# Reordering the start-up of a fused attention and mixture-of-experts kernel

**Profiler page.** The page is one execution under the profiler, slowest core; times in us unless marked ns, Lnnn a source line. Parts: engine busy times, 40 slices in busy tenths (PEclk is TensorE's granted clock), DMA queues, the critical chain, the costliest instruction groups (busy, mean ns, idle before and its releaser), DMA issues.

```text
span 854.8 us, 14519 instructions
## 1 busy us (share of the span) xinstructions
PE 812.8 (95%) x4760; PEld 470.1 (55%) x4760; DVE 587.3 (69%) x1371; ACT 488.1 (57%) x1099; POOL 341.5 (40%) x538
## 2 busy tenths in 40 slices
PE   7899999999999999999999988999998999999994
PEld 2233333434434334334334322599987999999993
DVE  2888888788888788788787897365676444444442
ACT  3276767767867767767767765643442444444441
POOL 2312214514415415316326115345474555555532
PEclk9789999999999999999999998999999999999998
DMA  4423123222322322322222336768553666666620
GB/s 131 118 69 106 29 84 89 94 81 75 101 75 75 100 76 75 100 75 75 76 82 69 130 143 219 304 238 267 209 187 132 223 223 219 223 220 219 207 91 1
DMA packets 62083, 113.45 MB, mean 133 GB/s; under 512 B 9711, under 2 KB 48371, under 8 KB 55987
## 3 DMA queue, kind: packets, MB, share of 16 engines
q1 hardware_dynamic: 56585, 97.70, 35.0%
q0 software_dynamic: 4992, 14.43, 5.1%
q10 hardware_dynamic: 432, 0.39, 0.2%
HBM read 74.34 MB, written 13.50 MB: 103 GB/s over the span
## 4 chain that ended last, share of the span: by engine, by line
PE 77%; DVE 10%; ACT 4%; POOL 3%; issue 3%; DMA 1%; SPq 0%; POOLq 0%; ACTq 0%; DVEq 0%
PE value_bank L546 14%; PE score_bank L532 12%; PE keyed_bank L539 11%; PE keyed_bank L746 6%; PE score_bank L746 6%; PE misc L756 6%; PE value_bank L756 6%; PE misc L486 6%; PE misc L495 3%; DVE row_max L1072 3%; ACT store L911 2%; PE misc L505 2%; POOL parts L1580 1%; DVE x_in L1380 1%; PE misc L481 1%
## 5 line engine op out<-in xcount | busy, mean ns | idle before, releaser
L1072 DVE TENSOR_REDUCE row_max<-score_bank 128x1 f32<-128x512 f32 x512 | 335.5, 680 | 79.9 <-PE score_bank L532 76.9
L911 ACT ACTIVATE store<-keyed_bank 128x512 f32<-128x512 f32 x512 | 293.3, 599 | 156.7 <-PE keyed_bank L539 153.6
L532 PE MATMUL score_bank<-store 96*128 96x512 bf16 x512 | 198.7, 392 | 4.7 <-DVE row_max L1072 3.6
L539 PE MATMUL keyed_bank<-store 99*128 99x512 bf16 x512 | 195.9, 385 | 6.0 <-ACT store L911 4.7
L546 PE MATMUL value_bank<-store,values 128*32 128x512 f32 x1024 | 136.6, 608 | 0.1
L532 PEld LDWEIGHTS score_bank<-store 96*128 96x128 bf16 x512 | 49.8, 98 | 158.0 <-DVE row_max L1072 119.0
L539 PEld LDWEIGHTS keyed_bank<-store 99*128 99x128 bf16 x512 | 49.8, 98 | 91.5 <-ACT store L911 61.0
L961 ACT ACTIVATE store<-keyed_bank,wqkv_room 128x128 f32<-128x128 f32 x152 | 43.3, 368 | 85.6 <-PE keyed_bank L746 85.6
L961 ACT ACTIVATE store<-score_bank,wqkv_room 128x128 f32<-128x128 f32 x160 | 45.6, 368 | 78.6 <-PE score_bank L746 78.6
L1476 POOL TENSOR_TENSOR parts<-rest,parts 128x512 bf16<-128x512 f32 x32 | 37.0, 1157 | 104.7 <-ACT parts L874 103.6
L756 PE MATMUL value_bank<-store 128*128 x320 | 72.4, 379 | 0.0
(11 more groups left out here) (181 smaller groups left out, 1045.6 us busy)
## 6 DMA issues: line engine op xcount, KB each, us to landing
store<-w1t SPq DMA_DIRECT2D x26, 1024.0 KB, 5.9
store<-parts SPq DMA_DIRECT2D x189, 128.0 KB, 2.4
values<-w1t SPq DMA_DIRECT2D x13, 1024.0 KB
rows_dram<-rows SPq DMA_DIRECT2D x8, 1024.0 KB, 4.5
store<-w2t SPq DMA_DIRECT2D x8, 1024.0 KB, 7.9
wqkv_room<-pack SPq DMA_DIRECT2D x39, 134.0 KB, 5.7
x_in<-x SPq DMA_DIRECT2D x8, 512.0 KB, 3.8
x_res<-x SPq DMA_DIRECT2D x8, 512.0 KB, 3.7
```

The costliest lines, as they stand in the source:

```text
L532: nc.tensor.matmul(score_bank[bank][:], QS[0:STACK, par, head, t * P:(t + 1) * P], KS[0:STACK, par, head, :], start=True, stop=True).then_ ...
L539: nc.tensor.matmul(keyed_bank[i % 2][:], KS[0:FULL, par, head, t * P:(t + 1) * P], QS[0:FULL, par, head, :], start=True, stop=True).then_i ...
L911: nc.scalar.activation(probs[:, g % 2, j, c, :], keyed_bank[i % 2][:], ACT.Exp).then_inc(s_exp, 1)
L1072: nc.vector.reduce_max(row_max[:, k, i:i + 1], score_bank[score_place(i)[0]][:], AX).then_inc(s_rowmax, 1)
```

**Timings so far.**

- median of 3 executions: 858.73 us (854.97 to 858.89)
- profiled execution: own time / span: 856.58 us / 854.8 us
- PE busy: 812.8 us (95%)
- DVE busy: 587.3 us (69%)
- ACT busy: 488.1 us (57%)
- POOL busy: 341.5 us (40%)
- mean granted clock of PE: 0.977
- chain of waits, share of the span: PE 77%, DVE 10%, ACT 4%, POOL 3%, issue 3%

**Task.**

```python
# x: (8, 512, 256) float32; 16 heads of 16; 8 experts, hidden size 1024
q, k, v = (heads(layernorm(x) @ W.T) for W in (Wq, Wk, Wv))
q, k = rope(q), rope(k)                 # the position is the batch index
a = softmax(q @ k.T / 4) @ v
x = x + layernorm(a)
f = layernorm(x)
expert = argmax(f @ centroids.T)        # one expert for each token
alpha = sigmoid(f . centroids[expert])
y = f + relu((layernorm(f) * g + b) @ W1e.T + b1e) @ W2e.T + b2e    # of that expert
x = x + layernorm(alpha * y + (1 - alpha) * f)
```

**Change tried.** In the start-up DVE normalises the first input in place of ACT, and POOL computes the reciprocal deviation before the shift; DVE copies one of the two transposed chunks. PE no longer waits for the transfers of the centroids and of the minus ones before its first transposes; they have semaphores of their own. There are 22 warming matmuls in place of 18. ACT and POOL make all parts of the first half of the stack before those of the second half. PE does the second value projection of batch 0, the transposes of batch 1 and the first value projection of batch 1 between the score tiles of the lead (`pe_lead_jobs`); the second value projection of batch 1 moves from slots 11 and 12 to slot 0 of the first batch. ACT normalises all four tiles of the second input.

```diff
-WARM = 18
+WARM = 22
-LOADS = 6
+LOADS = 4
...
+            sp.dma_start(KS[STACK:FULL, :, :, :], minus_ones).then_inc(s_ones_rows, 16)
             sp.wait_ge(s_fill, FILLS)
-            sp.dma_start(centT[:, :, 0:EXPERTS], cent_t.rearrange("(c p) e -> p c e", p=P)).then_inc(s_const, 16)
-            sp.dma_start(KS[STACK:FULL, :, :, :], minus_ones).then_inc(s_const, 16)
+            sp.dma_start(centT[:, :, 0:EXPERTS], cent_t.rearrange("(c p) e -> p c e", p=P)).then_inc(s_cent, 16)
             sp_load_x(sp, 1)
-            sp_stack(sp, 0, 0, 0, (0,))
-            sp_stack(sp, 0, 0, 0, (1,), (1, 2))
+            sp_stack(sp, 0, 0, 0, (0,), (0,))
+            sp_stack(sp, 0, 0, 0, (1,), (0, 1))
+            sp_stack(sp, 0, 0, 0, (0,), (2,))
+            sp_stack(sp, 0, 0, 0, (1,), (2,))
...
+        def pe_lead_jobs(pe, tile_no):
+
+            if tile_no in (1, 2):
+                pe.wait_ge(s_rest, 4)
+                pe_values(0, 1, (tile_no - 1,))
+            if tile_no == 14:
+                pe.wait_ge(s_normed, 2 * TILES)
+                pe.wait_ge(s_v, 1)
+                pe_normed_t(0)
+            if tile_no == 15:
+                pe.wait_ge(s_v, 2)
+                pe_normed_t(1)
+            if tile_no == 17:
+                pe.wait_ge(s_nT, 4)
+                pe_max_job(pe, 0, 0, 0)
+            if tile_no in (19, 21):
+                pe.wait_ge(s_nT, 4)
+                pe_values(1, 0, ((tile_no - 19) // 2,))
+
         def pe_jobs(pe, b, par, s, c, first, last):
 
             at = (s, c)
-            if at == (0, 0) and not last:
+            if first and at == (0, 0):
+                pe.wait_ge(s_mrest, 1)
+                pe_values(0, 1, (0,))
+            if first and at == (0, 2):
+                pe_values(0, 1, (1,))
+            if at == (0, 0) and not last and not first:
...
             pe_values(1, 0)
-            pe.wait_ge(s_rest, 4)
-            pe_values(0, 1)
             for tile_no in range(LEAD):
                 pe_score_tile(pe, tile_no)
-                if tile_no == 17:
-                    pe.wait_ge(s_v, 2)
-                    pe_max_job(pe, 0, 0, 0)
+                pe_lead_jobs(pe, tile_no)
+            pe.wait_ge(s_ones_rows, 16)
...
-            for t in range(TILES):
-                act_normed(act, 0, t)
             act.wait_ge(s_const, 16 * LOADS)
-            for c in range(CHUNKS):
-                act_normed_t(act, 0, c)
-            act_part(act, 0, 0, 1)
-            for job in range(1, 4):
-                act_part(act, 0, job, 1 - job % 2)
-                act_part2(act, 0, job - 1)
-                if job == 1:
-                    sp_stack(act, 0, 0, 0, (1,), (0,))
-            act_part2(act, 0, 3)
+            act_normed_t(act, 0, 0)
+            for half in range(2):
+                for job in (2 * half, 2 * half + 1):
+                    act_part(act, 0, job, 1 - job % 2)
+                for job in (2 * half, 2 * half + 1):
+                    act_part2(act, 0, job)
+                if half == 0:
+                    sp_stack(act, 0, 0, 0, (0,), (1,))
             for pair in range(2):
                 act_values(act, 0, 0, pair, 1 - pair)
-            for t in range(2):
+            for t in range(TILES):
                 act_normed(act, 1, t)
+            for c in range(CHUNKS):
+                act_normed_t(act, 1, c)
+            act_values(act, 1, 1, 0, 1)
...
             dve_moments(dve, 0, 0, s_xst, s_xmom)
+            dve.wait_ge(s_pool, 2)
+            for t in range(TILES):
+                dve_normalise(0, t, x_in[:, t, :], x_in[:, t, :], s_normed)
+            dve.wait_ge(s_nT_ps, 2)
+            nc.vector.tensor_copy(normedT[:, 1, :], misc[0][:]).then_inc(s_nT, 1)
             dve.wait_ge(s_const, 16 * LOADS)
-            for job in range(2):
+            for job in range(4):
                 dve_rest(dve, 0, job, 1 - job % 2)
             dve.wait_ge(s_x, 32)
             for t in range(TILES):
                 dve_stats(0, t, x_in[:, t, :], s_xst)
+            dve.wait_ge(s_scale[0], 1)
             dve_moments(dve, 0, 1, s_xst, s_xmom)
-            for job in range(2, 4):
-                dve_rest(dve, 0, job, 1 - job % 2)
```

More of the change, by code:

```diff
@@ L190, in build @@
         s_rowmax = sem("s_rowmax")
+        s_cent = sem("s_cent")
+        s_ones_rows = sem("s_ones_rows")
         s_mT_ps = sem("s_mT_ps")
@@ L512, in pe_feats_t, with pe_expert_scores @@
             last.then_inc(s_fT_ps, 1)
-        def pe_expert_scores(bank=misc[0]):
+        def pe_expert_scores(pe, bank=misc[0]):
+            pe.wait_ge(s_cent, 16)
             for c in range(CHUNKS):
@@ L590, in pe_out_job @@
             pe_out_t(bank)
+        def pe_lead_jobs(pe, tile_no):
[15 more added lines that the diff above has]
+                pe_values(1, 0, ((tile_no - 19) // 2,))
         def pe_jobs(pe, b, par, s, c, first, last):
             at = (s, c)
-            if at == (0, 0) and not last:
+            if first and at == (0, 0):
[4 more added lines that the diff above has]
+            if at == (0, 0) and not last and not first:
                 pe.wait_ge(s_normed, TILES * (b + 2))
[L597 to L600, removed]
+                pe.wait_ge(s_attn, 4 * b - 2)
                 pe_normed_t(0)
-            if at == (0, 2) and not last:
+            if at == (0, 2) and not last and not first:
                 pe.wait_ge(s_mrest, 4 * b + 1)
@@ L607, in pe_jobs @@
             if first and at == FIRST_MAX_AT:
+                pe.wait_ge(s_v, 4)
                 pe_max_job(pe, b, 1, 0)
@@ L625, in pe_jobs @@
                 pe.wait_ge(s_nT, 2 * (b + 1) + 2)
-                if not first:
+                if first:
+                    pe.wait_ge(s_v, 3)
+                else:
                     pe.wait_ge(s_mrest, 4 * b + 2)
@@ L676, in pe_jobs @@
                     pe_max_job(pe, b, 3, 0)
-            if at == (10, 0) and not last:
+            if at == (10, 0) and not last and not first:
                 pe.wait_ge(s_attn, 4 * b + 1)
                 pe_values(1, 0, (0,))
-            if at == (10, 3) and not last:
+            if at == (10, 3) and not last and not first:
                 pe_values(1, 0, (1,))
-            if at == (11, 1) and not last:
+            if at == (11, 1) and not last and not first:
                 pe.wait_ge(s_mrest, 4 * b + 4)
                 pe_values(0, 1, (0,))
-            if at == (12, 0) and not last:
+            if at == (12, 0) and not last and not first:
                 pe_values(0, 1, (1,))
             if at == (12, 2):
-                if last:
+                if first or last:
                     pe.wait_ge(s_attn, 4 * b + 1)
@@ L693, in pe_jobs @@
             if at == (12, 3) and not last:
-                pe.wait_ge(s_v, 2 * (b + 1) + 2)
+                if first:
+                    pe.wait_ge(s_mrest, 4)
+                else:
+                    pe.wait_ge(s_v, 2 * (b + 1) + 2)
                 pe_max_job(pe, b + 1, 0, 0)
@@ L706, in pe_jobs @@
                 pe.wait_ge(s_fT, 2 * b)
-                pe_expert_scores()
+                pe_expert_scores(pe)
             if at == (15, 3) and not first:
@@ L781, in pe_slot_step @@
                 pe.wait_ge(s_fT, 2 * BATCHES)
-                pe_expert_scores(side_bank)
+                pe_expert_scores(pe, side_bank)
             if n + 2 < SLOTS:
@@ L919, in act_jobs @@
             if not last:
-                if at in ((0, 1), (0, 3)):
+                if at in ((0, 1), (0, 3)) and not first:
                     act_normed_t(act, b + 1, c // 2)
+                if first and at == (1, 0):
+                    act_values(act, 1, 1, 1, 0)
                 if at in PART_AT:
@@ L926, in act_jobs @@
                     act_part2(act, b + 1, PART2_AT.index(at))
-                if at in ((11, 0), (12, 1)):
+                if at in ((11, 0), (12, 1)) and not first:
                     act_values(act, b + 1, 1 - par, s - 11, 12 - s)
@@ L1458, in pool_scale @@
                                     ALU.add).then_inc(s_pool, 1)
+            pool.wait_ge(s_pool, steps + 1)
+            nc.gpsimd.tensor_tensor(rstd[:, which, :], rstd[:, which, :], half_neg[:], ALU.pow).then_inc(s_pool, 1)
             nc.gpsimd.tensor_scalar(shift[:, which, :], moments[:, which, :, 0], -1.0, None,
                                     ALU.mult).then_inc(s_pool, 1)
-            pool.wait_ge(s_pool, steps + 2)
-            nc.gpsimd.tensor_tensor(rstd[:, which, :], rstd[:, which, :], half_neg[:], ALU.pow).then_inc(s_pool, 1)
             pool.wait_ge(s_pool, steps + 3)
```

**Forecast.** TensorE was taken to set the time from the loop on (busy 40.9 of 42.0 us), VectorE pacing the score tiles before it. The terms 2.9 + 1.9 + 2.1 + 2.0 = 8.9 us gave 850 us, range 845 to 856.

**After the run.** Faster: a run takes 0.6% less time than it did.

The median is 849.98 us, against 855.38 us for the kernel before in the runs beside it; the ratio is 0.994, 95% interval 0.9922 to 0.9957, so about 5.1 us (3.7 to 6.7). Two of the 22 executions of the kernel after ran in a slower state (933 us, granted clock 0.845) and are left out of the ratio. The profiled execution took 852.23 us with a span of 850.4 us, 4.4 us less than the span before.

What follows compares the result with a forecast made beforehand.

Steps and rivals of the forecast that it cites:

- The loop starts 2.9 us earlier: Before the attention loop: first row maximum 4.2 us earlier, less 1.3 us of growth in the lead, starts the loop 2.9 us earlier.
- The lead was forecast to grow by 1.3 us: Leading score tiles: about 4.9 us of added TensorE work, against 11.88 busy of 15.0 us, lengthens the lead by 1.3 us.
- the first row maximum at 22.5 us: Start-up: the row maxima, beginning at 26.74 us before, were to begin at 22.5 us, 4.2 us earlier.
- about 1 us from the normalisation: Start-up: VectorE's normalisation in place of ScalarE's pass, which ends at 10.92 us, brings the transposes about 1 us forward.
- 1.5 from the clock: Start-up, 13 to 17 us: four more warming matmuls put most of the stretch at 2.4 GHz, worth about 1.5 us.
- 1.9 from the second value projection: Start-up: the second value projection, 1.9 us of 3.76 us, goes into the lead, off the path to the first row maximum.
- 2.1 us of transposes: In the loop: eight transposes go out, 2.1 us at the lower clock.
- 2 us of slow clock: In the loop: with a fuller lead, the rest of the 6.3 us at 0.53 should run fast, another 2 us.
- One value pair out of slots 10 to 12, 1.9 us: In the loop: one value pair leaves TensorE's path, saving 1.9 us.
- The danger named: Slower case, chance 0.06: the clock falls in the lead, the loop starts near 51 us, and the time is about 863 us.
- Its price of 28.6 us: Lead, slower case: 14.3 us of full-speed TensorE work would take 28.6 us if the clock falls.

**Why the time came where it was forecast with little more than half of the gain.**

The main cause of the gain of 5.1 us (ratio 0.994, 0.9922 to 0.9957) is TensorE work taken out of the loop, where TensorE sets the time, into the 24 leading score tiles, where VectorE does: with these moves alone, on the old start-up, the kernel took 851.71 us (ratio 0.9964, 0.9939 to 0.9988) and was 3.17 us ahead at the start of the second batch (read at the fifth transposition of row maxima on TensorE). Of that, 2.29 us is work gone from slots 10 to 12 and 1.35 us comes in the first slots, which the fuller lead left at a granted clock of 1.00 instead of 0.53; 0.47 us was lost ahead of the loop. The new start-up alone gave 2.74 us there, about 0.7 of it because that execution's first projection came earlier than the whole change's, and 853.71 us (ratio 0.9979, 0.9957 to 1.0001). The intervals of the two kernels overlap, so it is the places in the profiles, and not the whole times, that put the moves first. The two add up to the whole within a microsecond: it has 5.04 us at the start of the second batch and keeps it to the end of the attention, within 0.3 us.

The forecast of 850 us agrees with the measured 849.98 us, but by luck. It set a gain of 8.9 us against a median of 858.73 us from three executions; in the runs beside the kernel after, the kernel before has a median of 855.38 us. With the measured 5.1 us the same base would have given 853.6 us, which is still inside the range. In the loop the mechanism was right and its sizes were too large; ahead of the loop the forecast had wrong what sets the first score. Counted at the start of the second batch, each of the three terms was too large:

- **The loop starts 2.9 us earlier: measured 1.38 us.** The lead was forecast to grow by 1.3 us and grew by 1.03. The step that failed is the first row maximum at 22.5 us, 4.2 us earlier; it came at 24.34 us, 2.40 earlier. The 4.2 us were about 1 us from the normalisation, 1.5 from the clock and 1.9 from the second value projection that goes behind the first score. The first projection came 0.40 us earlier in this profile, 1.07 to 1.24 in four other kernels with the same start-up; the clock was worth some 1.8 us (13.17 us from the first projection to the first score with the moves alone, 11.38 with the whole change but the old order of the parts); and the value projection, counted in full, was worth 0.19 us with the moves alone.

  The forecast let the projections and VectorE set the first score. What sets it is the stack, which in the kernel before can have been only some 0.2 us ahead of TensorE, to judge by those 0.19 us. In the kernel after its transfers go out from SP one behind another at some 0.6 us each, and the last one takes 2.54 us from its issue to its landing, while TensorE waits 1.21 us. With two more of these transfers moved from ScalarE to SP the first score came 0.98 us later, counted from the first projection, though TensorE, VectorE and POOL were ready no later. On the old start-up it is not this queue but POOL, the last part of K done at 23.68 us, that the stack waits for. And putting the old order of the parts back alone changed nothing (11.38 against 11.37 us from first projection to first score): making the first half's parts first had only moved the wait from POOL to SP's queue.

  The 1.38 us are also those of a late execution: with the old order of the parts, and with the second value projection of the next batch back in slots 11 and 12, the loop started 2.19 and 2.46 us earlier than before.
- **The first slots of the loop, 2.1 us of transposes and 2 us of slow clock: measured 1.36 us.** The forecast overlooked that the second value projection of the next batch came into that very place, 1.74 us on TensorE's path (twice 0.87). With that projection back in slots 11 and 12 the stretch gave 2.40 us, and slots 10 to 12 gave 1.04 us less in exchange: a move from one stretch of the loop to another with no net gain. Even the 2.40 us is below 4.1, because there fourteen row maxima in a row on VectorE (8.38 us) became the limit. What of the 2.40 us belongs to the transposes and what to the clock was not taken apart by a run. An estimate: four transposes take 0.44 us at 1.00, in the second batch of the kernel after, so eight left in place at that clock would have cost 0.88 us at most, and the clock alone would have given 1.5 of the 2.40 us or more.
- **One value pair out of slots 10 to 12, 1.9 us: measured 1.26 us**, the part of the 2.30 us gained there that stays when the second pair is put back. Before, each quarter of the two pairs stood on the chain of waits, with 0.86 to 0.87 us. With one pair out, 1.73 us leave that chain, but the score and keyed tiles on it take 16.59 us instead of 15.97; with both out, ScalarE stands there too, with two exponentials and a copy. The chain of waits of the kernel before, then of the kernel after:

```profile
81.59 0.87 PE misc L495 x4
...
84.87 0.86 PE misc L495 x4
...
86.60 0.86 PE misc L495 x4
...
89.88 0.86 PE misc L495 x4
```
```profile
84.66 0.45 ACT store L940
85.16 0.60 ACT store L940
85.76 0.50 ACT outT L915
86.39 0.63 PE misc L509 x4
```

The three measured terms, 1.38, 2.40 and 1.26 us, make up the 5.04 us.

On the clock the forecast was right in what it expects and partly wrong in the reason. The projections did run at 2.4 GHz: first projection to first part took 2.10 us instead of 3.40. But with 18 warming matmuls instead of 22 they did so too, at 1.00 from 13 to 17 us in its one execution: the earlier normalisation and the waits taken away had closed the gap in front of the transposes, from 2.08 us to 0.32. By these times neither would have done it alone, though no run took them apart. The forecast leaves the waits out, but on the old start-up, with the moves alone, the transposes stood until the minus ones had landed at 11.0 us, and in the kernel after the centroids still land at about 11.0 us. In the profile after, the 22 matmuls even held TensorE until 10.73 us, when the normalised input had been there since 10.02. The danger named, a lead that falls to 1.2 GHz under more work, did not come: with the jobs in it the lead was granted 0.89, without them 0.63, and 0.53 with the new start-up alone. Its price of 28.6 us was also too high: the lead before had TensorE busy for 11.88 us with the clock at 0.63 already, and 4.9 us of added work at half the speed makes that some 22 us, an estimate. (It counts the loop's start before from 41.3 us, where the profile has 41.73.)

On the queue of transfers the Trainium skill, DMA: Bandwidth & Descriptors, section "Issuing engines are not separate DMA queues", says that starting transfers from several engines saves only the time in which the sequencer starts them, and calls that time usually small beside the transfer itself. The trace agrees with the first half: two more transfers started by SP cost 0.98 us. It also shows what the second can hide: at 0.59 to 0.68 us an issue is a quarter of the 2.54 us of a transfer, but nine issues in a row fill 5.93 of the 11.37 us from the first projection to the first score.

**What to carry to other kernels.**

Work moved out of a stretch is worth what the next limit there leaves of it: look at which engine takes over before adding up the durations of what goes, and see what is put in its place. When several steps end in one wait, count the transfers that feed it and who issues them: here ten transfers from one queue were a serial stage, and reordering the work before it only changed who waits. Filling a stretch that another engine paces with useful work can keep TensorE's clock up: here the lead went from 0.63 to 0.89. And read a start-up from more than one execution: the same one began its projections 0.8 us apart.

**What the runs showed of the hardware.**

The warming matmuls double their pace at different moments in the same program. They start at 3.28 or 3.29 us in every kernel here, with the same weights and data. Their weight loads come every 0.43 us at first and then every 0.2 us. The change came at 8.38 us in the profile after, and at 6.62 to 7.09 us in the four other kernels with the same 22 matmuls. On the old start-up it came at 6.67 us (the kernel before) and 6.19 us (the moves alone). The granted clock reads 1.00 for before and after over 3.3 to 9 us, so it does not show the step. In the kernel after the warming ended at 10.73 us, in the four others at 9.80 to 10.06, for nothing that the program did, and its first projection started 0.67 to 0.84 us later than theirs. The timeline of the kernel after, weight loads of the warming:
```profile
7.96 0.15 PEld L828 LDWEIGHTS score_bank<-rest 128*32 128x32 bf16 x1 [0.28 <-issue]
8.38 1.84 PEld L828 LDWEIGHTS score_bank<-rest 128*32 128x32 bf16 x9 [0.28 <-issue]
```
An idle TensorE cost twice here: with all transfers on SP the 3.01 us of waiting for the stack were followed by a granted clock of 0.68 from 22.7 to 26.7 us, and a first score 0.98 us later became a first keyed matmul 2.5 us later, both counted from the first projection. Waits of 1.21 us (the kernel after) and 1.38 us (the moves alone) at the same place were followed by 1.00.
